# Two-layer attention and mixture-of-experts block: the global attention's scores and values tiled in units of four heads

**Profile.** How to read it: one execution, slowest core, us unless ns; L and a number is a source line. 1 busy time by engine, 2 the same in 40 slices (tenths; PEclk the granted TensorE clock), 3 DMA queues, 4 the chain that set the end, 5 groups by cost and what they waited for, 6 DMA issues and landing times. The chain is left out here.

```text
span 463.0 us, 8519 instructions
## 1 busy us (share of the span) xinstructions
PE 358.1 (77%) x2448; PEld 202.4 (44%) x2449; DVE 227.2 (49%) x728; ACT 226.4 (49%) x359; POOL 132.2 (29%) x196
## 2 busy tenths in 40 slices
PE   3289999988677999899877962049999999999500
PEld 2142343364544233443555532016667666666300
DVE  3743234647565656665465455703344344344255
ACT  3167668665463856467564622005444444444203
POOL 8124323400000432124671042701323323323320
PEclk9999999998998999799999995559999999999955
DMA  5750001010000000000010000211111111111053
GB/s 149 304 254 1 3 0 47 1 51 2 1 1 1 1 0 1 1 2 1 30 54 13 2 29 18 83 36 30 40 40 46 41 40 46 41 40 45 24 181 91
DMA packets 18028, 20.76 MB, mean 45 GB/s; under 512 B 2897, under 2 KB 15873, under 8 KB 17617
## 3 DMA queue, kind: packets, MB, share of 16 engines
q0 software_dynamic: 2928, 11.45, 6.8%
q1 hardware_dynamic: 14784, 8.85, 6.8%
q10 hardware_dynamic: 288, 0.11, 0.1%
HBM read 14.03 MB, written 6.38 MB: 44 GB/s over the span
## 5 line engine op out<-in xcount | busy, mean ns | idle before, releaser
L914 ACT ACTIVATE probs<-ps_s 128x1024 f32<-128x1024 f32 (+2 forms) x128 | 115.6, 917 | 56.6 <-PE ps_s L589 37.6
L482 POOL TENSOR_SCALAR_AFFINE_SELECT probs<-probs 128x256 f32<-128x256 f32 (+1 forms) x96 | 49.5, 516 | 159.9 <-ACT probs L914 159.4
L610 PE MATMUL ps_o<-probs,v 128*32 128x128 f32 (+3 forms) x512 | 73.6, 445 | 1.0 <-POOL probs L482 1.0
L509 POOL DMA_INDIRECT expert_rows<-by_sin,idu x39 | 37.3, 958 | 99.9 <-DVE by_sin L1369 99.9
L589 PE MATMUL ps_s<-qT,kT 128*128 128x512 f16 (+3 forms) x256 | 53.3, 314 | 3.6 <-DVE kT L1128 2.1
L1357 DVE TENSOR_TENSOR probs<-probs,ps_s 128x512 f32<-128x512 f32 x39 | 26.9, 689 | 52.3 <-PE ps_s L795 52.3
L1000 ACT ACTIVATE probs<-ps_s 128x512 f32<-128x512 f32 x39 | 23.3, 597 | 47.1 <-PE ps_s L794 47.1
L491 POOL DMA_INDIRECT routed_rows<-x,slot x32 | 31.3, 979 | 45.2 <-DVE slot L1238 36.1
L808 PE MATMUL ps_w<-mlp_down_sb,probs 128*128 x312 | 41.4, 276 | 1.2 <-DVE by_sin L1369 1.2
L794 PE MATMUL ps_s<-gate_sb,by_sin 128*128 x78 | 41.4, 613 | 0.5 <-ACT by_sin L1006 0.5
L795 PE MATMUL ps_s<-up_sb,by_sin 128*128 x78 | 40.7, 604 | 0.0
(11 more groups left out here) (198 smaller groups left out, 486.8 us busy)
## 6 DMA issues: line engine op xcount, KB each, us to landing
by_cos<-routed_rows SPq DMA_DIRECT2D x40, 66.0 KB, 1.8
gate_sb<-in_gate_t POOLq DMA_DIRECT2D x1, 2048.0 KB, 8.0
up_sb<-in_up_t POOLq DMA_DIRECT2D x1, 2048.0 KB, 12.3
mlp_down_sb<-in_down_t POOLq DMA_DIRECT2D x1, 2048.0 KB, 16.7
v<-expert_rows SPq DMA_DIRECT2D x4, 512.0 KB, 5.7
x_in<-in_x_tok SPq DMA_DIRECT2D x4, 256.0 KB, 2.8
xT<-in_x_feat SPq DMA_DIRECT2D x4, 256.0 KB, 3.7
expert_rows<-by_sin,idu POOLq DMA_INDIRECT x39, 2.2
```

Source lines behind the costliest of these rows:

```text
L482: nc.gpsimd.affine_select(out=tri, in_=tri, compare_op=ALU.is_ge, fill=0.0, base=0, pattern=[[0, len(js)], [1, P]], channel_multiplier=-1) ...
L509: nc.gpsimd.indirect_dma_start(parts, bass.IndirectOffsetOnAxis(ap=idu[n][:, 0:1], axis=0), ys[n], None).then_inc(placed[n], 16)
L610: last = nc.tensor.matmul(ps_o[32 * j:32 * j + HW, c // 2, P * kt:S], v1[u][:, kt, j, c % 2, :], p[:, step * h:step * h + width], start=(k ...
L914: nc.scalar.activation(prob_heads(g, len(js), step, width), src, ACT.Exp, scale=SCALE).then_inc(exped.sem, 1)
```

**Timings so far.**

| what | value |
|---|---|
| median of three runs | 464.74 us (462.96 to 467.12) |
| the profiled execution's own time | 464.77 us |
| its span in the trace | 463.0 us, 8519 instructions |
| PE busy | 358.1 us (77%) |
| ScalarE busy | 226.4 us (49%) |
| VectorE busy | 227.2 us (49%) |
| GpSimd busy | 132.2 us (29%) |

**Task.**

```python
D, H, KVH, HD, LAT, WIN = 128, 16, 4, 8, 32, 32      # 16 query heads share 4 key heads
def sdpa(q, k, v, mask):
    scores = jnp.einsum('bhqd,bhkd->bhqk', q, k) / np.sqrt(HD)
    scores = jnp.where(mask, scores, -1e+30)
    return jnp.einsum('bhqk,bhkd->bhqd', jax.nn.softmax(scores, axis=-1), v)

def global_latent_attn(x, wq, w_kv_down, w_k_up, w_v_up, wo):
    q = split_heads(x @ wq, H)
    latent = x @ w_kv_down
    k, v = split_heads(latent @ w_k_up, KVH), split_heads(latent @ w_v_up, KVH)
    q, k = qk_norm(rope(q)), qk_norm(rope(k))
    k, v = repeat_kv(k), repeat_kv(v)
    return merge_heads(sdpa(q, k, v, causal)) @ wo
...
x = hidden                                            # (4, 512, 128)
x = x + global_latent_attn(rmsnorm(x, norm1_w), ...)
x = x + local_gqa_attn(rmsnorm(x, norm2_w), ...)      # same, with 0 <= i - j < 32
x = _layernorm(hidden + x)
x = _layernorm(x + experts(x))                        # top 2 of 8 experts
```

**Change tried.** Keys of the global layer are kept compact: one [128, 512] tile with the four heads' 32 rows under each other, in place of one zero-padded tile a head, so that a score matmul contracts over the head's 32 rows. The local layer keeps its padded tiles. The 24 groups of a global call become 20 groups of exactly 1,024 columns, two key heads each; two groups make a unit of four heads. For a pair of query heads a call has five units: key tile 0 (512 columns a head), then key tiles 3 and 1 packed together (128 + 384), for each of the two, and last key tile 2 of both (256 + 256). The value matmuls of a unit are issued together, four heads in a row, two units after their scores. The steps of the work beside stay at their numbers, in 24 steps where there were 27.

```diff
-GROUPS = (24, MB)
+GROUPS = (20, MB)
+QUADS = GROUPS[0] // 2
+UNITS = (QUADS, MB)
...
-        kT = [sb(f"kT{u}", [P, KVH, PAD + S], F16) for u in range(HALVES)]
+        kT1 = [sb(f"kT1_{u}", [P, S], F16) for u in range(HALVES)]
+        kT2 = [sb(f"kT2_{u}", [P, KVH, PAD + S], F16) for u in range(HALVES)]
...
+        LAG_QUADS = 2
...
-        def groups1(n):
-            c, g = divmod(n, 6)
-            kt, js = [(0, (0, 1)), (0, (2, 3)), (1, (0, 1)), (1, (2, 3)), (2, (0, 1, 2, 3)), (3, (0, 1, 2, 3))][g]
-            width = S - P * kt
-            return kt, c, js, width, (512 if len(js) == 2 else width)
+        def parts1(k):
+            cp, r = divmod(k, 5)
+            c = 2 * cp + r // 2
+            return ([(0, c, 0, 512)], [(3, c, 0, 128), (1, c, 128, 384)], [(2, 2 * cp, 0, 256), (2, 2 * cp + 1, 256, 256)])[(0, 1, 0, 1, 2)[r]]
+        def diagonals(g, k):
+            step, width = ((512, P), (512, 2 * P), (256, P))[(0, 1, 0, 1, 2)[k % 5]]
+            tri = probs[g % PN][:, :].rearrange("p (h n) -> p h n", n=step)[:, :, 0:width]
+            return tri, [[0, 1024 // step], [0, width // P], [1, P]]
...
                     if l == 0:
-                        kt, c, js, width, step = groups1(n)
-                        for h, j in enumerate(js):
-                            last = nc.tensor.matmul(ps_s[:, g % 2, step * h:step * h + width],
-                                                    kT[u][:, j, PAD + P * kt:PAD + P * kt + P],
-                                                    qT[u][:, c, P * kt:S], start=True, stop=True)
+                        for kt, c, off, width in parts1(n // 2):
+                            for h in range(2):
+                                j = 2 * (n % 2) + h
+                                rows_j = slice(HW * j, HW * j + HW)
+                                last = nc.tensor.matmul(ps_s[:, g % 2, 512 * h + off:512 * h + off + width],
+                                                        kT1[u][rows_j, P * kt:P * kt + P], qT[u][rows_j, c, P * kt:S], start=True, stop=True)
...
+                def value1(k):
+                    g = first[0, u] + 2 * k
+                    pe.wait_ge(masked[u].sem, masked[u].at(it, 2 * k + 2))
+                    bank = k // 5
+                    if k % 5 == 0:
+                        o[bank].wait_free(pe)
+                    for kt, c, off, width in parts1(k):
+                        for j in range(KVH):
+                            col = 512 * (j % 2) + off
+                            last = nc.tensor.matmul(ps_o[32 * j:32 * j + HW, bank, P * kt:S], v1[u][:, kt, j, c % 2, :],
+                                                    probs[(g + j // 2) % PN][:, col:col + width],
+                                                    start=(kt == 0 and c % 2 == 0), stop=(kt == 2 and c % 2 == 1),
+                                                    skip_group_check=True)
+                    if k % 5 == 4:
+                        o[bank].lend(o_out[0][u], it, bank + 1)
+                    last.then_inc(pv.sem, 1)
...
+                if l == 0:
+                    for k in range(QUADS + LAG_QUADS):
+                        if k < QUADS:
+                            score(2 * k)
+                        for work in beside:
+                            work(2 * k)
+                        if k < QUADS:
+                            score(2 * k + 1)
+                        if k == LAG_QUADS:
+                            pe.wait_ge(v_ready[l][u].sem, v_ready[l][u].at(it, 1))
+                        if k >= LAG_QUADS:
+                            value1(k - LAG_QUADS)
+                        for work in beside:
+                            work(2 * k + 1)
...
-                act.wait_ge(pv.sem, pv.at(it, max(g - PN + 1, 0)))
-                if l == 0:
-                    kt, c, js, width, step = groups1(n)
-                else:
-                    js, width, step = range(2), 512, 512
-                src = ps_s[:, g % 2, 0:len(js) * step].rearrange("p (h n) -> p h n", n=step)[:, :, 0:width]
-                nc.scalar.activation(prob_heads(g, len(js), step, width), src, ACT.Exp, scale=SCALE).then_inc(exped.sem, 1)
+                act.wait_ge(pv.sem, consumed(it, g - PN))
+                nc.scalar.activation(probs[g % PN][:, :], ps_s[:, g % 2, :], ACT.Exp, scale=SCALE).then_inc(exped.sem, 1)
...
-                for j in range(KVH):
-                    rows_j = slice(HW * j, HW * j + HW)
-                    last = nc.vector.tensor_copy(kT[u][rows_j, j, PAD:PAD + S], ps_w[rows_j, 0, :].bitcast(F16)[:, 0:S])
-                    if j < KVH - 1:
-                        chain.do(last)
+                if l == 0:
+                    last = nc.vector.tensor_copy(kT1[u][:, :], ps_w[:, 0, :].bitcast(F16)[:, 0:S])
+                else:
+                    for j in range(KVH):
+                        rows_j = slice(HW * j, HW * j + HW)
+                        last = nc.vector.tensor_copy(kT2[u][rows_j, j, PAD:PAD + S], ps_w[rows_j, 0, :].bitcast(F16)[:, 0:S])
+                        if j < KVH - 1:
+                            chain.do(last)
```

More of the change, by code:

```diff
@@ L283, in block_program @@
         masked = [Event(sem(f"masked{u}"), GROUPS[0]) for u in range(HALVES)]
-        pv = Event(sem("pv"), 2 * sum(GROUPS), start=1)
+        pv = Event(sem("pv"), 2 * sum(UNITS), start=1)
         o_out = [[Event(sem(f"o_out{l}_{u}"), (2, QT)[l], start=l) for u in range(HALVES)] for l in range(2)]
@@ L319, in block_program @@
         first = {(0, 0): 0, (0, 1): GROUPS[0], (1, 0): 2 * GROUPS[0], (1, 1): 2 * GROUPS[0] + GROUPS[1]}
+        first_unit = {(0, 0): 0, (0, 1): UNITS[0], (1, 0): 2 * UNITS[0], (1, 1): 2 * UNITS[0] + UNITS[1]}
         LAG = 3
+        LAG_QUADS = 2
         te_sb = sb("te_sb", [P, TILES + 1], I32)
@@ L372, in block_program, with unit_of, consumed @@
         fin_s = sb("fin_s", [P, 3, B * QT])
-        def groups1(n):
-            c, g = divmod(n, 6)
-            kt, js = [(0, (0, 1)), (0, (2, 3)), (1, (0, 1)), (1, (2, 3)), (2, (0, 1, 2, 3)), (3, (0, 1, 2, 3))][g]
-            width = S - P * kt
-            return kt, c, js, width, (512 if len(js) == 2 else width)
-        def prob_heads(g, count, step, width):
-            return probs[g % PN][:, 0:count * step].rearrange("p (h n) -> p h n", n=step)[:, :, 0:width]
+        def parts1(k):
[6 more added lines that the diff above has]
+            return tri, [[0, 1024 // step], [0, width // P], [1, P]]
+        def unit_of(g):
+            return g // 2 if g < first[1, 0] else first_unit[1, 0] + g - first[1, 0]
+        def consumed(it, g):
+            if g < 0:
+                it, g = it - 1, g + 2 * sum(GROUPS)
+            return pv.at(it, unit_of(g) + 1) if it >= 0 else 1
         block = ctx.enter_context(nc.Block())
@@ L447, in _ @@
             for u in range(HALVES):
-                nc.gpsimd.memset(kT[u][:, :, :].bitcast(F32), 0.0).then_inc(pool_own, 1)
+                nc.gpsimd.memset(kT2[u][:, :, :].bitcast(F32), 0.0).then_inc(pool_own, 1)
                 nc.gpsimd.memset(v2[u][:, :, :, :], 0.0).then_inc(pool_own, 1)
@@ L480, in masks @@
                     pool.sem_inc(pool_passed, 1)
-                    tri = prob_heads(g, len(js), step, P)
+                    tri, pattern = diagonals(g, n // 2)
                     nc.gpsimd.affine_select(out=tri, in_=tri, compare_op=ALU.is_ge, fill=0.0, base=0,
-                                            pattern=[[0, len(js)], [1, P]], channel_multiplier=-1).then_inc(masked[u].sem, 1)
+                                            pattern=pattern, channel_multiplier=-1).then_inc(masked[u].sem, 1)
             def scatter(it, u):
@@ L596, in score @@
                             last = nc.tensor.matmul(ps_s[:, g % 2, 256 * j:256 * j + 256],
-                                                    kT[u][:, j, BLK * n:BLK * n + P],
+                                                    kT2[u][:, j, BLK * n:BLK * n + P],
                                                     qT[u][:, :, BLK * n:BLK * n + BLK], start=False, stop=True)
                     last.then_inc(scores.sem, 1)
-                def value(n):
-                    g = first[l, u] + n
-                    p = probs[g % PN]
-                    if l == 0:
[L605 to L615, removed]
-                    else:
[L617 to L620, removed]
-                        for j in range(KVH):
[L622 to L626, removed]
-                    last.then_inc(pv.sem, 1)
@@ new lines, in value2 @@
+                def value2(n):
+                    g = first[1, u] + n
+                    p = probs[g % PN]
+                    pe.wait_ge(exped.sem, exped.at(it, g + 1))
+                    t = n // 2
+                    if n % 2 == 0:
+                        o[t % 2].wait_free(pe)
+                    for j in range(KVH):
+                        last = nc.tensor.matmul(ps_o[32 * j:32 * j + HW, t % 2, 256 * (n % 2):256 * (n % 2) + 256],
```

(37 more changed lines are left out.)

**Predicted.** TensorE was taken to bound the global calls (busy 23.63 of 25 us), with ScalarE the limit if scores also sped up. Sum: 464.7 - 10 - 7 - 1.2 + 2 = 448.5 us; predicted 448 us, 8 times in 10 between 437 and 458.

**After the run.** Faster: a run takes 4.0% less time than it did.

| kernel | median us (lowest to highest) | ratio to before, 95% interval |
|---|---|---|
| before | 465.62 (462.96 to 467.12) | |
| changed | 446.07 (442.34 to 448.93) | 0.9595 [0.9547, 0.9643] |

What follows compares the result with a forecast made beforehand.

Steps and rivals of the forecast that it cites:

- four of 512 columns cost what two did: Global calls' value matmuls: four heads cost about a pair's 1.06 us, saving 17 us at key tile 0, 10 at tile 1.
- Both ways a call of the first pass ends at 26 to 28 us: First-pass global calls: whether or not scores run two at a time, each ends at 26 to 28 us, 5 us less.
- The single key copy: Ahead of the first global call: one key copy takes away some 1.2 us, three copies of 0.42 us.
- A gain of 3.5 us in each call of the second pass: Second-pass global calls, already waiting on the VectorE chain (21.45 us busy, clock 0.86): 3.5 us less each.
- About 1 us lost in each pass ahead of the local calls: Last transposes (step 22) have one step behind them, not four, before local calls need keys: about 1 us each, two calls.
- the way to 472 us: Global calls: TensorE, waiting between units, gets its lower clock, matmuls take near twice as long, time ends at 472 us.

**Why the prediction was right, and which of its steps were not.**

The forecast was 448 us, with 437 to 458 as range; 446.07 us was measured.

**The main cause is the value matmuls issued four heads in a row.** The prediction took it that four of 512 columns cost what two did, which with the 384-column ones made 17 and 10 us less. The 512- and 384-column matmuls went from 33.8 and 23.6 us to 19.4 and 15.1 us (14.4 and 8.5 us less, with some of them at the lower clock), and the whole group of value matmuls from 73.6 to 47.0 us, 26.6 us less. At the full clock four heads of 512 columns take just the time of the old pair:

```profile
35.48 1.07 PE L626 MATMUL ps_o<-probs,v 128*32 128x512 f32 x8
```

(x8 are four matmuls of two records each.) Shown by taking it away: with the value matmuls back in pairs the changed kernel took 458.6 us, and with padded keys beside it 466.8 us against 445.2 us with fours. So four heads in a row are worth 12.5 us beside the compact keys and 21.7 us without them. The Trainium skill, "TensorEngine Tiling (Array Packing)", Key Properties, says that different tiles of the array can execute weight loads and matmuls in parallel; for 128x32 tiles this trace agrees, with four matmuls in 1.07 us where two took 1.06.

**"Both ways a call of the first pass ends at 26 to 28 us", whether or not the scores speed up: right in kind, for the first call in number.** Score work fell from 53.3 to 31.7 us. With the padded keys put back alone the time was 445.2 us, and the first two calls took 27.2 and 30.3 us against 27.3 and 30.0 us. The second call of 30.0 us lies above the forecast, but before it was 35.4 us, not the 32 that the prediction took, so the saving (5.4 us, after 6.2 in the first, for 5 forecast) was nearly as sized. What TensorE waited for most at the scores in the changed kernel is ScalarE, as forecast: 36.7 us in 48 waits, where it was 21.6 us in 32. Before, and then after:

```profile
PEld ps_s L589 <- ACT probs L914: 21.6, 32, 1.4
```

```profile
PEld ps_s L606 <- ACT probs L948: 36.7, 48, 2.2
```

That ScalarE alone sets the length of the call isn't shown: 20 exponentials starting every 0.93 us are 18.6 us of 27.3, and a small activation behind each exponential, some 1.4 us more of ScalarE's time a call, lengthened these calls by 1.1 and 0.3 us.

**The single key copy was to save 1.2 us ahead of the first call, about right:** the first exponential came 1.7 us sooner; with four copies put back it came 1.9 us later than in the changed kernel.

**A gain of 3.5 us in each call of the second pass, mis-sized:** they gained 2.2 and 2.8 us. They were also longer before than the 35 us that the prediction took, 40.8 and 42.2 us.

**About 1 us lost in each pass ahead of the local calls, with fewer steps behind the last transposes: not seen.** The stretch of the first pass's local calls was 1.2 us shorter (49.08 to 47.87 us), and with the padded keys put back as long as before (49.04 us). From the first exponential of the second pass's local calls to the end 1.2 us was lost, 0.5 us of it up to their last exponential (41.5 to 41.9 us), and no run shows by what. So 2.0 us too much forecast for the second pass's global calls and 2.0 us of loss that did not come cancel each other. That the total came out within 2 us is in part luck.

**The clock, named as the way to 472 us, was the step that I understood least.** I tied a lower clock to TensorE waiting between units, with no cost for it in the sum. The granted clock of the third and fourth call did fall, from 0.96 and 0.92 to 0.82 and 0.83. But with padded keys, the same four-head values and the same kind of waits it was 0.95 and 0.91, and with the compact keys and values in pairs, where TensorE waits less, it was 0.84 in both. With score matmuls on 32 rows made to run one after the other, as long as the padded ones, it was 0.76 and 0.74, and the kernel took 458.4 us against 445.2 us with padded keys. In the third call these two kernels did the same 93 matmul records at the full clock in 9.67 and 9.77 us of busy time; then the clock fell with 32 rows and not with 128. So 32-row score matmuls go with a lower clock at equal work. No run shows by what: the number of rows in use, which of them, or the single key copy on VectorE. Over the two calls the three kernels profiled with 128-row scores spent 10.0, 10.6 and 13.8 us at the lower level, the five with 32-row scores 23.7 to 44.5 us; each is one profiled execution. Over whole executions the difference is small: the mean clock was 0.885 to 0.906 in four of the changed kernel and 0.899 to 0.918 in four with padded keys.

It shows at the start too. The value matmuls of the first unit in the changed kernel, then with padded keys:

```profile
30.65 1.94 PE L626 MATMUL ps_o<-probs,v 128*32 128x512 f32 x8
```

```profile
32.26 1.06 PE L624 MATMUL ps_o<-probs,v 128*32 128x512 f32 x8
```

The same eight records take 1.94 us in one and 1.06 in the other: the compact kernel still runs at 1.2 GHz, though the view of stretches prints 1.00 there (the first clock event of this trace is at 34.7 us, a step to the full level). The unit at 35.48 us is the first at full speed. The padded kernel had kept TensorE busier before, from 24 to 28.5 us almost without a stop. The kernel with 32-row scores in turn came to the full clock only at 36.2 us, after about 7 us of work with hardly a pause.

So the 21.6 us that the compact keys took off TensorE came out as no time beside four-head values. Against the kernel with padded keys put back, the start came 1.9 us sooner and the first pass's local calls were 1.2 us shorter, but the third and fourth call were 2.5 and 0.6 us longer, and the rest is equal within 0.3 us. That the third and fourth call are longer through the clock (low for 27 us in place of 11) is argued from these runs, not shown by itself. The Trainium skill, "TensorE: Matmul & The Clock Gate", Part 1, says that the gate is set by how busy TensorE has been recently, and has the two levels 1.2 and 2.4 GHz. The levels agree with the trace. But busy time as the profile counts it doesn't settle the clock here: after 9.67 us of 11.57 it fell, after 9.77 of 11.41 it held, and the two kernels differ in the rows that their score matmuls use (and in one key copy for four). Here the measurement decides.

**The packing had no gain of its own in the sum, and had none:** with 16 exponentials fewer and groups of even size, but padded keys and values in pairs, the kernel took 466.8 us, 0.4% more than before.

**What to carry to other kernels.**

Where the outputs of matmuls are 32 columns wide, issue all four of a set together: at 512 columns a pair took 1.06 us and a four 1.07 us. Before narrowing the contraction of a matmul to save TensorE time, compare with the zero-padded form: narrow rows were worth 8.2 us while TensorE was the bound and nothing once it wasn't, and a lower granted clock went with them in the second pass. When two savings act on one engine, run all four combinations; either one alone misleads on the other.

**What the runs showed of the hardware that was not expected.**

- Two score matmuls of 512 fp16 columns on different groups of 32 rows take 0.39 us together, on 128 rows 0.60 us, both at the full clock; on one and the same group of 32 rows it was 0.60 us too. Below, the compact and then the padded kernel:

```profile
36.48 0.39 PE L606 MATMUL ps_s<-qT,kT 32*128 32x512 f16 x2
```

```profile
30.81 0.60 PE L604 MATMUL ps_s<-qT,kT 128*128 128x512 f16 x2 [0.30 <-ACT probs L946]
```

- In the second pass the granted clock went with the rows that matmuls use: 0.95 and 0.91 on 128 rows, 0.76 and 0.74 on 32 rows at the same number, size and order of score matmuls. In the second call of the first pass it was 1.00 on both.
- A profile can print a clock of 1.00 ahead of the first clock event while the matmuls take twice their time (1.94 us against 1.06 us): compare durations of one form.
- ScalarE activations overlap: with records of 1.02 us, exponentials of 1,024 columns start every 0.93 us, and a 0.23 us activation between two of them delays the next by only about 0.07 us. The Trainium skill, "ScalarE: Activation LUTs", What ACT_TABLE_LOAD costs, says that back-to-back activations overlap by about 93 ns; this trace agrees, with 1.02 - 0.93 = 0.09 us.
